# Attention and expert layer on eight cores: one 112-row last token tile, four gate/up jobs behind the attention loop, one swap product a batch, reordered sums and loads

### Which function is being tuned?

```python
# x (8, 56, 256), context (8, 1500, 256), mask (8, 1500)
q, k, v = proj(layernorm(x), Wq, bq), proj(context, Wk, bk), proj(context, Wv, bv)   # 16 heads of 16
scores = clip(q @ k.T / 4, -50, 50); scores = where(attend, scores, -50)
probs = softmax(scores); probs = probs / (probs.sum() + 1e-8)
delta = nan_clean((probs @ v) @ Wo.T + bo)
x = x + layernorm(clip(residual_scale, 0, 0.3) * delta) * gamma + beta
t = layernorm(x).reshape(448, 256)
s = sigmoid(t @ gate_w)                    # 64 experts in 8 groups
ids = the best 6 of s + bias within the best 4 groups; w = 2.5 * s[ids] / s[ids].sum()
# an expert takes its first CAP = 48 tokens, in the order of all 448 tokens
y[token] = sum of w * (silu(t @ w_gate[e]) * (t @ w_up[e])) @ w_down[e] over its experts that have room
x = x + y + (silu(t @ ws_gate) * (t @ ws_up)) @ ws_down
```

### Which lines change?

The tiles behind the core's own are cut as 56, 112, 112 and 112 rows, so the tile of batches 4 and 5 is finished two batches earlier than the last one, of batches 6 and 7, and only one tile is routed behind the loop (the last third of the other's routing is left there too, ahead of the last batch's division). Four of the 17 gate/up jobs move from steps `hc` 4 of batches 3 to 6 to the tail. DVE separates outputs and softmax sums by two pairs of products straight from PSUM, in place of ACT's copy to SBUF and two products on DVE; the sums then need one swap product on PE where they needed two and one against the identity. `sum_head` moves from the fourth and fifth side step to the first two. The small weights are loaded ahead of the second batch's head, the first four gate/up pieces later and one at a time, the heads earlier, and the down pieces in another order. One sum of `x` and `beta` on POOL is made ahead of the branch. The diff, cut:

```diff
-TILES = ((0, S), (S, TT), (S + TT, TT), (S + 2 * TT, TT), (S + 3 * TT, S))
+TILES = ((0, S), (S, S), (TT, TT), (2 * TT, TT), (3 * TT, TT))
-LAST_OF = (0, 2, 4, 6, 7)
+LAST_OF = (0, 1, 3, 5, 7)
-JOB_STEPS_OF = {2: (4, 5), 3: (0, 4, 5), 4: (0, 4, 5), 5: (0, 4, 5), 6: (0, 4, 5), 7: (0, 4, 5)}
+JOB_STEPS_OF = {2: (4, 5), 3: (0, 5), 4: (0, 5), 5: (0, 5), 6: (0, 5), 7: (0, 4, 5), B: (0, 5, 0, 5)}
-        swap_sb = sb("swap_sb", [128, 2, 128])
+        swap_sb = sb("swap_sb", [128, 128])
-        own = sb("own", [128, PR])
+        own = sb("own", [128, 2, PR])
-            return PS[0:rows, T_BANK, 384:384 + E] if t != NT - 2 else PS[0:rows, O_BANK, 0:E]
+            return PS[0:rows, T_BANK, 384:384 + E]
-        QUERIES = (slice(0, S), slice(S, FIRST), slice(FIRST, FIRST + TT), slice(FIRST + TT, TOK))
-        QUERIES_OF = (0, 1, 1, 2, 2, 3, 3, 3)
+        QUERIES = (slice(0, S), slice(S, TT), slice(TT, 2 * TT), slice(2 * TT, TOK))
+        QUERIES_OF = (0, 1, 2, 2, 3, 3, 3, 3)
@@ SyncE
-            load_head(1, 0)
-            load_head(1, 1)
...
                 sp.dma_start(dst[:], src).then_inc(small_in, 16)
+            load_head(1, 0)
+            load_head(1, 1)
-            loads = [((-1, STEPS), 0, (load_piece, r)) for r in range(RAW)]
+            loads = [(((0, 4), (1, 0), (1, 2), (1, 4))[r], 1, (load_piece, r)) for r in range(RAW)]
-            loads += [(job_steps[JOBS - RAW + wd_slot(p)], 1, (load_down, p)) for p in range(2)]
-            loads += [((b - 3, 3 + k), 0, (load_head, b, k)) for b in range(2, B) for k in range(KH)]
+            loads += [((b - 3, k), 0, (load_head, b, k)) for b in range(2, B) for k in range(KH)]
-            for p in (2, 3, 6, 7, 4, 5):
+            for p in (2, 3, 4, 5, 1, 0, 6, 7):
@@ ScalarE
-            def save_output(b):
-                act.wait_ge(pv_done, (b + 1) * TC)
-
-                after(act, aoT_ready, b - 1)
-                after(act, den_psum, b - 1)
-                nc.scalar.copy(o_sb[:, b % 2], o_psum).then_inc(o_saved, 1)
+                if hc == 0 and u + 2 < B:
+                    sum_head(u + 2, 0)
                 if hc in (1, 2) and v < B:
                     keys(v, hc - 1)
+                if hc == 1 and u + 2 < B:
+                    sum_head(u + 2, 1)
...
-                if hc in (3, 4) and u + 2 < B:
-                    sum_head(u + 2, hc - 3)
...
-            save_output(B - 1)
+            gate_up_saved(JOBS - 3)
             silu_shared()
             for i in range(FIN):
                 silu_part(i)
+                if i < FIN - 1:
+                    gate_up_saved(JOBS - 2 + i)
             nc.scalar.activation(warm[:], ident[0:1, 0:1], ACT.Exp)
-            tokens_turned(NT - 2)
-            exp_logits(NT - 2)
@@ VectorE
+            def masked(i, y):
+                return side_sb[:, (i + y) % 2:(i + y) % 2 + 1]
+
             def attention_output(b):
+                if b:
+                    dve.wait_ge(pv_done, (b + 1) * TC)
+                    for i in (1, 0):
+                        ins = nc.vector.scalar_tensor_tensor(out=own[:, i], in0=o_psum[:, 0], scalar=masked(i, 0), in1=o_extra[:, b, i],
+                                                             op0=ALU.mult, op1=ALU.add)
+                    step(ins)
+                    for i in (1, 0):
+                        nc.vector.scalar_tensor_tensor(out=own[:, i], in0=o_psum[:, 1], scalar=masked(i, 1), in1=own[:, i],
+                                                       op0=ALU.mult, op1=ALU.add).then_inc((o_saved, den_ready)[i], 1)
...
-                step(nc.vector.scalar_tensor_tensor(out=own[:], in0=o_sb[:, b % 2, 0], scalar=side_sb[:, 0:1], in1=o_extra[:, b, 0],
-                                                    op0=ALU.mult, op1=ALU.add))
-                step(nc.vector.scalar_tensor_tensor(out=own[:], in0=o_sb[:, b % 2, 1], scalar=side_sb[:, 1:2], in1=own[:],
-                                                    op0=ALU.mult, op1=ALU.add))
+                dve.wait_ge(den_ready, b + 1)
                 dve.wait_ge(den_psum, b + 1)
...
+            route(NT - 2, 2)
             attention_output(B - 1)
-            token_first(NT - 2)
...
             token_delta(NT - 1)
-            token_second(NT - 2)
             token_moments(NT - 1)
             hidden_part(0)
             token_first(NT - 1)
             hidden_part(1)
             token_second(NT - 1)
-            route(NT - 2, 0)
             hidden_part(2)
-            route(NT - 2, 1)
             hidden_part(3)
-            route(NT - 2, 2)
             for stage in range(3):
                 route(NT - 1, stage)
@@ TensorE
             def denominators(b):
-                pe.wait_ge(o_saved, b + 1)
+                pe.wait_ge(den_ready, b + 1)
                 token_bank_next(den_read, b + 1)
-                swap_products(o_sb[:, b % 2], o_extra[:, b]).then_inc(den_psum, 1)
+                mm(den_bank, swap_sb[:], own[:, 1], start=True, stop=True).then_inc(den_psum, 1)
...
+                    if (u, hc) in JOBS_AT:
+                        gate_up(JOBS_AT[u, hc])
                     denominators(u - 1)
...
+            gate_up(JOBS - 3)
             denominators(B - 1)
+            gate_up(JOBS - 2)
             project_output(NT - 1)
-            turn_tokens(NT - 2)
-            logits(NT - 2)
+            gate_up(JOBS - 1)
+            gate_up(JOBS)
             turn_hidden(0)
```

More of the change, by code:

```diff
@@ L47 @@
 TT = 2 * S
-TILES = ((0, S), (S, TT), (S + TT, TT), (S + 2 * TT, TT), (S + 3 * TT, S))
+TILES = ((0, S), (S, S), (TT, TT), (2 * TT, TT), (3 * TT, TT))
 NT = len(TILES)
-LAST_OF = (0, 2, 4, 6, 7)
-FIRST = S + TT
-REST = TOK - FIRST
+LAST_OF = (0, 1, 3, 5, 7)
 E, TOPK, F = 64, 6, 96
@@ L130, in build @@
         room_b = sb("room_b", [128, 2 * NT * H])
-        room_c = sb("room_c", [128, 2 * KH * (TT + S)])
+        room_c = sb("room_c", [128, 4 * KH * TT])
         room_r = sb("room_r", [128, 4 * KH * KP], F32R)
@@ L153, in build @@
         g_ctx = room_b[:, 0:KH * KP].rearrange("p (k t) -> p k t", k=KH)
-        clean_a = room_c[:, 0:KH * (TT + S)].rearrange("p (j t) -> p j t", j=KH)
-        clean_m = room_c[:, KH * (TT + S):].bitcast(I32).rearrange("p (j t) -> p j t", j=KH)
+        clean_a = room_c[:, 0:2 * KH * TT].rearrange("p (j t) -> p j t", j=KH)
+        clean_m = room_c[:, 2 * KH * TT:].bitcast(I32).rearrange("p (j t) -> p j t", j=KH)
         cT_hi = place(room_r, 2 * KH * KP).rearrange("p (b k t) -> p b k t", b=2, k=KH)
@@ L171, in build @@
         p_sb = room_p[0:KC + 1, 0:3 * NH * S].rearrange("p (b r j x) -> p b r j x", b=3, r=ROW_TILES, j=KH)
-        o_sb = room_b[:, 1664:1664 + 4 * PR].rearrange("p (b y x) -> p b y x", b=2, y=2)
         o_extra = sb("o_extra", [128, B, 2, PR])
-        own = sb("own", [128, PR])
+        own = sb("own", [128, 2, PR])
         rden = sb("rden", [128, PR])
@@ L229, in build @@
         s_psum, exp_done, p_ready, pv_done, o_saved = (sem(n) for n in ("s_psum", "exp_done", "p_ready", "pv_done", "o_saved"))
-        den_psum, den_read, aoT_ready = sem("den_psum"), sem("den_read"), sem("aoT_ready")
+        den_ready, den_psum, den_read, aoT_ready = sem("den_ready"), sem("den_psum"), sem("den_read"), sem("aoT_ready")
         bv_ready, bias_psum, bias_saved = sem("bv_ready"), sem("bias_psum"), sem("bias_saved")
@@ L238, in build @@
         hT_psum, hT_saved, y_half = sem("hT_psum"), sem("hT_saved"), sem("y_half")
-        g_step, g_qT, g_copied, g_den = sem("g_step"), sem("g_qT"), sem("g_copied"), sem("g_den")
+        g_step, g_qT = sem("g_step"), sem("g_qT")
         g_loaded, g_c_hi, g_c, g_k_psum, g_k, g_v_psum, g_v, g_q, g_s_psum, g_exp, g_p, g_pv, g_saved = (
@@ L460, in _ @@
             place_queries(1, 1, qbd_ready)
+            pool.wait_ge(small_in, 16 * 12)
+            nc.gpsimd.tensor_tensor(x_sb[:], x_sb[:], beta_bc[:].unsqueeze(1).to_broadcast([TT, NT, H]), ALU.add
+                                    ).then_inc(xb_ready, 1)
             def general():
@@ L475, in _ @@
             nc.gpsimd.tensor_copy(bv_cols[:], bv_sb[:].unsqueeze(2).to_broadcast([128, KH, TT])).then_inc(bv_ready, 1)
[L477 to L481, removed]
             def token_roots(t, first):
@@ L489, in _ @@
                         context_lo(u + 1)
-                    if u == 1 and hc == 0:
-                        shift_tokens()
                     t = finished_tile(u - 2)
@@ L502, in _ @@
                         token_roots(t, True)
-            token_roots(NT - 2, False)
             token_roots(NT - 1, True)
@@ L625, in first_side @@
                 if hc == 1:
-                    turned_saved(2, QUERIES[1], token_columns(TT))
+                    turned_saved(2, QUERIES[1], token_columns(S))
                     values(0, 1)
@@ L639, in first_side @@
                 if hc == 5:
-                    turned_saved(4, QUERIES[3], token_columns(TT + S))
+                    turned_saved(4, QUERIES[3], token_columns(2 * TT))
                     values(1, 1)
```

(56 more changed lines are left out.)

### What does the profiler show before the change?

One profiled execution on the slowest core, in us unless ns is written; L12 is line 12 of the kernel. 1 busy time (PEld: TensorE's weight loads), 2 busy tenths in 40 slices (PEclk: granted clock), 3 DMA queues, 4 the chain that ended last, 5 costly groups with the idle time before them and its releaser, 6 DMA issues. The chain is left out here.

```text
span 184.9 us, 4545 instructions; the slowest of 8 cores (181.5 to 184.9 us)
## 1 busy us (share of the span) xinstructions
PE 146.8 (79%) x1816; PEld 108.4 (59%) x1816; DVE 113.5 (61%) x348; ACT 91.4 (49%) x157; POOL 33.7 (18%) x39
## 2 busy tenths in 40 slices
PE   0648980699895699999998999998999434949990
PEld 0547860598664589578568568567564223815660
DVE  2864374502895991787673597494677898866100
ACT  2236744229349247756946946945453942510000
POOL 5331310200900420400420220132000212000000
PEclk9999998559999659999999999999999975675999
DMA  6891476999955411793698896393189997000000
GB/s 122 244 285 70 128 196 164 342 320 319 310 184 136 150 50 14 241 297 129 213 327 269 266 307 234 100 284 132 21 300 350 315 307 248 0 4 0 0 4 23
DMA packets 11166, 34.23 MB, mean 185 GB/s; under 512 B 2124, under 2 KB 5396, under 8 KB 11140
## 3 DMA queue, kind: packets, MB, share of 16 engines
q1 hardware_dynamic: 10294, 33.84, 58.6%
q10 hardware_dynamic: 846, 0.05, 0.4%
HBM read 33.83 MB, written 0.06 MB: 183 GB/s over the span
## 5 line engine op out<-in xcount | busy, mean ns | idle before, releaser
L542 ACT ACTIVATE room_p<-PS,sc_bias,sc_scale 125x896 f32<-125x896 f32 (+1 forms) x24 | 26.3, 1097 | 9.6 <-PE PS L1165 9.4
L1147 PE MATMUL PS<-room_r,room_w 128*128 128x376 f32 x96 | 24.0, 395 | 4.4 <-DVE room_r L944 2.6
L1156 PE MATMUL PS<-room_w,room_r 128*125 128x256 f32 (+1 forms) x144 | 23.8, 316 | 0.0
L1147 PEld LDWEIGHTS PS<-room_r,room_w 128*128 128x128 f32 x96 | 18.9, 222 | 8.0 <-issue 4.9
L426 POOL TENSOR_TENSOR rstd<-var_eps,neg_half 112x1 f32<-112x1 f32 (+2 forms) x13 | 9.0, 692 | 77.7 <-DVE var_eps L786 77.7
L855 DVE TENSOR_SCALAR room_p<-room_p 125x896 f32<-125x896 f32 (+1 forms) x24 | 21.3, 897 | 3.0 <-ACT room_p L542 2.6
L1286 PE MATMUL PS<-w_raw,ownT 128*64 128x384 f32 x128 | 23.1, 495 | 0.0
L1156 PEld LDWEIGHTS PS<-room_w,room_r 128*125 128x125 f32 (+1 forms) x144 | 20.5, 210 | 1.5 <-issue 0.6
L1165 PE MATMUL PS<-q_bd,k_sb 32*125 32x112 f32 (+1 forms) x384 | 18.5, 310 | 2.4 <-issue 1.5
L522 ACT ACTIVATE room_x<-room_x 128x1125 f32<-128x1125 f32 x16 | 18.4, 1151 | 0.0
L834 DVE TENSOR_SCALAR room_x<-head_sum,keep 128x2 f32<-128x2 f32 x8 | 1.8, 228 | 26.4 <-ACT room_x L522 26.4
(11 more groups left out here) (148 smaller groups left out, 219.1 us busy)
## 6 DMA issues: line engine op xcount, KB each, us to landing
w_raw<-in_wgu SPq DMA_DIRECT2D x16, 768.0 KB, 8.8
room_x<-in_head SPq DMA_DIRECT2D x16, 562.5 KB, 5.3
w_raw<-in_wd SPq DMA_DIRECT2D x4, 768.0 KB, 8.2
room_x<-in_tail SPq DMA_DIRECT2D x8, 375.0 KB, 8.1
room_x<-in_wd SPq DMA_DIRECT2D x2, 768.0 KB, 9.3
room_p<-in_wd SPq DMA_DIRECT2D x2, 768.0 KB, 13.3
x_sb<-in_x SPq DMA_DIRECT2D x1, 448.0 KB, 10.0
room_a<-in_wq SPq DMA_DIRECT2D x1, 256.0 KB, 3.1
```

Of the source, the lines that this page charges most:

```text
L542: return nc.scalar.activation(p[0:rows].rearrange("p r j x -> p r (j x)"), score_banks(rows), ACT.Exp, bias=sc_bias[0:rows, b, chunk:chunk ...
L1147: ins = mm(PS[:, j, 0:KP], w, c, start=(i == 0), stop=(i == len(terms) - 1))
L1156: ins = mm(dst, x, w, start=(i == 0), stop=(i == len(terms) - 1))
```

### How long did it take before?

| what | value |
|---|---|
| time, median of 3 runs | 186.15 us (185.26 to 186.49) |
| time of the profiled execution | 186.95 us |
| its span, on the slowest of 8 cores | 184.9 us (others from 181.5) |
| PE matmul / weight load busy | 146.8 us (79%) / 108.4 us (59%) |
| DVE / ACT / POOL busy | 113.5 us (61%) / 91.4 us (49%) / 33.7 us (18%) |
| moved by DMA | 34.23 MB, mean 185 GB/s |

### Faster or slower?

New time over old: 0.966, so faster.

| | kernel before | changed kernel |
|---|---|---|
| time, median | 186.32 us (185.26 to 186.55, 4 runs) | 180.0 us (179.16 to 181.86, 4 runs) |
| ratio | | 0.966, 95% interval 0.959 to 0.972 |
| the same pair on another chip | 187.31 us (7 runs) | 177.76 us (4 runs), ratio 0.951, interval 0.947 to 0.955 |
| span of the typical core (median of 8) | 184.3 us | 174.9 to 175.6 us in three runs, 174.3 to 175.2 on the other chip |

The change makes the kernel faster by 6.3 us, or by 9.5 on the other chip. The typical core became about 9 us faster in both places. The rest of the difference is in the spread: the slowest core stood 1.7 to 3.3 us above the typical one in the first timing and 1.1 to 1.5 us in the second.

The account below looks back on a forecast made before the run. TensorE was taken to bound the loop from the third batch, DMA the early stretch, VectorE the tail: 186.15 less 7.0 (loop), 1.0 (early) and 3.4 (tail) gave 174.75 us, predicted as 174.8, range 170 to 180 us.

Parts of the forecast that it names:

- 7.0 were forecast: Attention loop from the third batch on: 8.9 us less TensorE work, less 1.9 us for VectorE, gives 7.0 us.
- Four gate/up jobs leave a loop in which TensorE is full, 5.8 us: Attention loop: four gate/up jobs at 1.44 us each leave TensorE, 5.8 us saved; in the tail they cost nothing.
- One swap product in place of three gives 3.9 us: Attention loop: one swap product of about 0.3 us replaces three, 0.55 us in each of seven batches, 3.9 us.
- 1.9 us that VectorE's added work takes: Attention loop: two more VectorE products a batch and the extra tile's routing take 1.9 us off the gain.
- The extra tile in the loop puts back 0.8 us of TensorE work: Attention loop: one more tile is turned and routed there, which adds about 0.8 us of TensorE work.
- Early, 1 us from the loads: Between 26 and 46 us, DMA-busy: taking gate/up pieces out of the queue gives about 1 us, no more.
- strongest way to a slower kernel: Loop and tail: VectorE's late separation holds weighing and division, tail jobs delay the hidden turn; about 189 us, slower chance 0.04.
- The tail gives 3.4 us: Behind the loop, VectorE leading: 3.0 us and 1.3 us saved as one tile leaves, 0.9 us back, 3.4 us net.
- The 0.9 us that the separation was to cost there: Tail: the sums wait for four VectorE products in place of one copy, which puts back 0.9 us.

### Why was the prediction right in its direction, and where its sum went wrong?

The forecast was 174.8 us, 11.4 us less, with a range of 170 to 180 us; measured were 6.3 us less (180.0 us, the edge of that range), and 9.5 us less on another chip. **The main cause of the gain is that work left the full attention loop: four gate/up jobs, 5.8 us. Of the shortfall two parts were found. The softmax sums' division is now prepared on VectorE, which was counted as a gain of TensorE time and opened new waits (about 2.7 us); and in the first timing the slowest core stood further above the others than in the second (about 1.2 us).** By stages, batches 2 to 7 gave 5.3 us where 7.0 were forecast, the tail 4.9 where 3.4 were, batches 0 and 1 0.6 where 1.0 was. Point by point, with batches counted from 0 and by the typical core (the median of the eight cores' spans), which fell from 183.4 to 174.6 us:

- *Four gate/up jobs leave a loop in which TensorE is full, 5.8 us, and cost nothing in the tail.* Right in size: with the four jobs put back (and the down weights' loads with them) the typical core took 5.8 us more and the kernel 0.984 of the time before, where it took 0.951 to 0.966. They run in the tail beside VectorE's chain: the tail takes 37.0 us with them and 37.5 without. Where the 5.8 us lie was only half right: 1.3 us in each of batches 4 to 6, none in batch 3, 2.6 us in the last batch, where the clock was at half for 6.8 us and not for 3.4.
- *One swap product in place of three gives 3.9 us, less part of 1.9 us that VectorE's added work takes.* This is the step that failed. The product took 0.40 us and not 0.3, so the sum should have had 0.45 us a batch, not 0.55. And even these did not come by themselves. With ScalarE's copy and the three products put back, and the gate/up job behind them as before, the typical core took 2.7 us less than the changed kernel, 171.9 us, and the kernel 0.939 of the time before (0.930 to 0.948). With the job behind the one swap product and nothing else changed, it took 176.1 us and 0.970 (0.963 to 0.977). Between these two runs only the separation differs: on VectorE it costs the typical core 4.2 us, and batches 4 to 6 take 12.9, 12.6 and 12.9 us in both. The job ahead of the swap product wins back 1.5 us on the typical core: 2.1, 0.7 and 0.7 us in batches 3, 4 and 6, less 0.9 in the last.
- *Why it costs.* VectorE now makes four products that TensorE's swap product and the next batch's first weighing wait for. In batch 1 TensorE waited 1.8 us for them and 1.3 us for GpSimd behind them, where it waits 0.7 and 0.7 with the copy; then the granted clock fell from 2.4 to 1.2 GHz for 3.4 us on most cores, and the batch took 22.7 us against 19.9. The last batch took 15.8 us against 13.5. The rows on the clock agree with the Trainium skill, "TensorE: Matmul & The Clock Gate", Part 1, that a gate passes all or half of the clock by how busy the array has been. A wait can so cost twice, once itself and once in the matmuls behind it: a gate/up job took 2.83 us behind the last batch's wait of 2.6 us, and 1.44 elsewhere. For the changed kernel as it stands the 2.7 us are likely rather than shown, since the interval of the run with the copy back touches that of the changed kernel's second timing (0.947 to 0.955).
- *The extra tile in the loop puts back 0.8 us of TensorE work.* Too little. TensorE's wait for that tile's norm in the last batch, 2.6 us, was not in the sum; with the wait alone taken away (the tile turned from other data) the batch took 14.9 us instead of 15.8. Of its 2.9 us of growth 1.7 are the clock's: with the job behind the swap product one core's clock stayed up and it took 13.2 us for the last batch, while cores with the same waits and a clock at half for 3.4 us took 14.9.
- *Early, 1 us from the loads.* That batches 0 and 1 took 0.6 us less in all is luck: two large terms nearly cancel, 3.8 us less in batch 0 and 3.2 more in batch 1. The first is not due to the loads. With VectorE's order in batch 0 put back (the second batch's summed key ahead of other work), which the prediction passed over, batch 0 took 18.4 us again and the kernel 183.0 us.
- *The loads and the early head sums themselves, for which the sum had nothing beyond that 1 us.* They are a precondition: put back alone, with everything else changed, the kernel took 205.9 us, 1.097 of the time before. VectorE then waited 17.6 us for ScalarE's late sums (16.9 in the kernel before, where nothing hung on it) and reached the separation late, for which TensorE waited 19.4 us. This is the wait that the prediction named first in its strongest way to a slower kernel, and these loads and sums prevent it. With the copy on ScalarE as well, the same old order cost 12 us, not 24.
- *The tail gives 3.4 us.* The mechanism held, the size was low: 41.9 us became 37.0. The down products took 10.6 us instead of 11.5, which was not in the sum. The 0.9 us that the separation was to cost there did not show: the tail took 38.1 us with the copy back.
- *The metric is the slowest core.* The sum was made for one core. In the first timing the slowest stood 1.7 to 3.3 us above the typical one, and its clock was the lowest of the eight (0.909, 0.896 and 0.913, where most had 0.917 to 0.93); in the second it stood 1.1 to 1.5 us above. That alone is more than a microsecond of the 6.3 against 9.5 us.

The parts don't add up, since each run puts one back among the others. The new cut of the tiles was not run by itself. Batch 2 took 2 us less than before, and this went away with the copy back (16.1 us): TensorE then waited 2.5 us there for VectorE's work on a token tile, and 0.6 us without the copy.

### What carries over to other kernels?

Before moving a copy from an engine with slack to one that makes other things in order, ask what stands ahead of it there: its latency becomes that of everything ahead, and a saving of 0.45 us of TensorE time a batch was outweighed by the waits in three batches. When several reorderings come in one change, cost each alone: two lines' places on VectorE were worth 4 us here, and the order of the loads and head sums 24. A short new wait on TensorE can cost its length again in the clock, so fill it: a gate/up job ahead of the swap product was worth 1.5 us on the typical core and 3 to 4 us on the slowest.

### What did the runs show of the hardware?

The granted clock can differ between cores that run the same program with the same waits. In one execution, with the gate/up job behind the swap product, TensorE waited 1.2, 0.5 and 0.4 us in the last batch on each of three cores compared; the clock stayed up on one, and fell to half for 3.4 us on the second and for 6.8 us on the third, and the batch took 13.2, 14.9 and 16.4 us.

VectorE operations on SBUF were stretched where they met GpSimd's. In the kernel before, three of the 24 clamps took 2.6 us instead of 0.62, each beside GpSimd's 1.77 us subtraction (timeline, core 7):

```profile
90.67 2.60 DVE L855 TENSOR_SCALAR room_p<-room_p 125x896 f32<-125x896 f32 x1
...
91.02 1.77 POOL L441 TENSOR_TENSOR room_r<-room_x,room_r 128x752 fp32r<-128x752 f32 x1
```

In the changed kernel no clamp took more than 1.31 us, as behind the first batch the two no longer met; the clamps' sum fell from 21.6 to 15.6 us. With the copy on ScalarE it was the 0.34 us product from SBUF that met the subtraction (core 1) and took 1.75 us:

```profile
42.22 1.78 POOL L438 TENSOR_TENSOR room_r<-room_x,room_r 128x752 fp32r<-128x752 f32 x1 [8.63 <-ACT room_r L522]
42.37 1.75 DVE L856 SCALAR_TENSOR_TENSOR own<-room_b,side_sb,o_extra 128x112 f32<-128x112 f32 x1
```

The trace agrees here with the Trainium skill, "SBUF — State Buffer", section "Who interferes with whom", which has VectorE and GpSimd share one pair of ports under an exclusive lock. The clamp in the first rows started 0.35 us ahead of the subtraction and was held all the same.
